# Bank of the turned row maxima and place of the second key product in the opening of a 16-head attention

**Trace summary.** The page is one execution under the profiler, slowest core; times in us unless marked ns, Lnnn a source line. Parts: engine busy times, 40 slices in busy tenths (PEclk is TensorE's granted clock), DMA queues, the critical chain, the costliest instruction groups (busy, mean ns, idle before and its releaser), DMA issues. The chain is left out here.

```text
span 574.4 us, 14386 instructions
## 1 busy us (share of the span) xinstructions
PE 508.1 (88%) x4673; PEld 338.5 (59%) x4673; DVE 428.3 (75%) x1165; ACT 396.2 (69%) x1109; POOL 288.9 (50%) x511
## 2 busy tenths in 40 slices
PE   5986889999999999999889999899999778779990
PEld 3664566666666666664345555555565545558880
DVE  3586888888888888885654577868677877898881
ACT  3444678778887888887566677677677646568980
POOL 0583773222222222111144355868687656379884
PEclk9998999999999999999999999999999989899996
DMA  8600799999997000000100000010123002425520
GB/s 346 275 1 3 211 301 297 291 292 290 300 299 189 0 0 0 1 2 0 38 1 2 2 2 2 30 38 31 47 69 137 29 30 80 127 90 150 142 78 11
DMA packets 48534, 60.76 MB, mean 106 GB/s; under 512 B 2488, under 2 KB 45509, under 8 KB 47574
## 3 DMA queue, kind: packets, MB, share of 16 engines
q1 hardware_dynamic: 45686, 53.59, 32.2%
q0 software_dynamic: 2784, 6.37, 3.2%
HBM read 18.30 MB, written 42.10 MB: 105 GB/s over the span
## 5 line engine op out<-in xcount | busy, mean ns | idle before, releaser
L1565 DVE TENSOR_REDUCE nm<-SC 128x8 f32<-128x1024 f32 x64 | 75.3, 1218 | 29.2 <-PE SC L1074 28.6
L1462 DVE TENSOR_REDUCE room_w<-SC 128x512 f32<-128x2048 f32 x32 | 73.3, 2290 | 14.2 <-PE SC L926 14.2
L2079 ACT ACTIVATE room_p<-ST 128x1024 f32<-128x1024 f32 x64 | 62.1, 1021 | 22.3 <-PE ST L1092 22.3
L600 POOL TENSOR_TENSOR spread<-parts,units 128x48 bf16<-128x48 bf16 x32 | 8.9, 277 | 124.2 <-DVE parts L1452 124.2
L1985 ACT ACTIVATE room_w<-room_w,shift 128x128 f32<-128x128 f32 x128 | 49.7, 390 | 16.8 <-DVE shift L1469 16.8
L1976 ACT ACTIVATE room_w<-ST,cv 128x128 f32<-128x128 f32 x128 | 36.5, 367 | 15.6 <-PE ST L941 15.6
L941 PEld LDWEIGHTS ST<-room_w 128*128 128x128 f32 x256 | 33.0, 191 | 16.9 <-issue 16.2
L797 POOL DMA_INDIRECT out<-room_v,id_r x39 | 39.5, 1013 | 6.9 <-issue 6.0
L895 PE MATMUL ST<-room_w 128*128 128x136 f32 x256 | 36.9, 289 | 6.7 <-ACT turned L2002 5.3
L1994 ACT ACTIVATE room_w<-room_w,inv 128x128 f32<-128x128 f32 x128 | 41.0, 409 | 2.4 <-DVE inv L1474 2.4
L636 POOL TENSOR_TENSOR ctx_t<-room_w 128x512 f32<-128x512 f32 x24 | 30.6, 1273 | 21.2 <-PE SC L926 21.2
(11 more groups left out here) (297 smaller groups left out, 1383.7 us busy)
## 6 DMA issues: line engine op xcount, KB each, us to landing
sorted_rows<-w SPq DMA_DIRECT2D x8, 4290.0 KB, 38.9
room_v<-sorted_rows SPq DMA_DIRECT2D x39, 130.0 KB, 2.1
x_t<-xT SPq DMA_DIRECT2D x2, 1024.0 KB, 8.1
ctx_t<-adj SPq DMA_DIRECT2D x1, 2048.0 KB, 16.6
room_w<-x SPq DMA_DIRECT2D x8, 256.0 KB, 3.0
room_w<-mask SPq DMA_DIRECT2D x1, 1536.0 KB
w<-weights SPq DMA_DIRECT2D x1, 1228.0 KB, 8.6
x_t<-w SPq DMA_DIRECT2D x1, 1032.0 KB, 4.8
```

The lines of the kernel that those rows point to most:

```text
L1462: dve.tensor_reduce(logit[:, :, :], SC[:, :, :].rearrange("p b (i m) -> p b m i", i=TYPES), AX_X, ALU.max)\
L1565: dve.tensor_reduce(nm[:, v % 2, 2 * PER_R * pair:2 * PER_R * (pair + 1)], SC[:, 2 * pair:2 * pair + 2, :].rearrange("p r (i n) -> p (r i) ...
L2079: act.activation(ex[:, v % 2, 2 * pair:2 * pair + 2, :], ST[:, 2 * pair:2 * pair + 2, :], ACT.Exp)\
```

**Timings so far.**

| what | value |
|---|---|
| median of 3 runs | 576.88 us (576.7 to 577.24) |
| the profiled execution: its time | 576.25 us |
| its span | 574.4 us |
| TensorE busy (PE) | 508.1 us, 88% |
| VectorE busy (DVE) | 428.3 us, 75% |
| ScalarE busy (ACT) | 396.2 us, 69% |
| GpSimd busy (POOL) | 288.9 us, 50% |
| mean granted TensorE clock | 0.978 |

**Task.**

```python
qkv = x @ wi.T + bi                       # x: (32, 128, 128), 16 heads of 8
q, k, v = (heads(t) for t in jnp.split(qkv, 3, axis=-1))
scores = jnp.einsum('bhqd,bhkd->bhqk', q, k) / jnp.sqrt(hd)
attn = jax.nn.softmax(scores, axis=-1)
o = jnp.einsum('bhqk,bhkd->bhqd', attn, v)
...
x = _layernorm(x + attn_out, ln1_g, ln1_b)
moe_out = _hier_moe(x, ...)
```

**Modification.** The turned maxima of batches 0 to 4 (GB is 4) go to bank 3 of ST instead of bank 2 of SC. Their transposes move ahead, right behind the wait for the previous batch's exponentials, and the last of the four turned-score products waits for the copy. Key product 1 and its output move from step -1 of the loop into the last round but one (`g == G - 2`). The gate's sums and folds move one step later, from u = -1 and 0 to u = 0 and 1. ScalarE's order in the loop is otherwise as it was.

```diff
-        MT = SC[:, 2, 0:GT // 2].bitcast(BF16)
+        MT, MT_FIRST = SC[:, 2, 0:GT // 2].bitcast(BF16), ST[:, 3, 0:GT // 2].bitcast(BF16)
+        tops_bank = lambda v: MT_FIRST if v <= GB else MT
@@ TensorE, rounds
                 if last_round and g == G - 2:
                     scores(0)
+                    pe.wait_ge(S("value_ready"), 1)
+                    key(1, X0)
@@ TensorE, turned_scores
                 for r in range(ROWS_R):
                     at = slice(STRIP * r, STRIP * (r + 1))
+                    if v <= GB and r == ROWS_R - 1:
+                        pe.wait_ge(S("mt_out"), v + 1)
                     pe.matmul(ST[:, r, :], k_s[at, g % 2, b * N:(b + 1) * N],
@@ TensorE, turn_tops
-                    mm = pe.transpose(MT[:, i * N:(i + 1) * N], nmp[:, v % 2, i, :], ident_h[:, :])
+                    mm = pe.transpose(tops_bank(v)[:, i * N:(i + 1) * N], nmp[:, v % 2, i, :], ident_h[:, :])
@@ TensorE, lower_banks_free
-                if u in (0, 1):
-                    pe.wait_ge(S("gate_consts"), 5 if u == 0 else 7)
+                if u in (1, 2):
+                    pe.wait_ge(S("gate_consts"), 5 if u == 1 else 7)
@@ TensorE, pieces
-                if b == 3 and far:
+                if b == 3 and far and later > 1:
                     key(later, Y0)
-                if u == -1:
+                if u == 0:
                     gate_sums()
-                if u == 0:
+                if u == 1:
                     gate_folds()
@@ TensorE, loop
                 pieces(u)
                 if batch(u):
                     pe.wait_ge(S("ex_ready"), 2 * u + 2)
+                if batch(u + 1) and u + 1 <= GB:
+                    if u < 0:
+                        pe.wait_ge(S("u_out"), STEPS + 1)
+                    turn_tops(u + 1)
...
                 if batch(u + LEAD):
                     pe.wait_ge(S("tops_ready"), 2 * (u + LEAD + 1))
-                if batch(u + 1):
+                if batch(u + 1) and u + 1 > GB:
                     turn_tops(u + 1)
@@ ScalarE, rounds
                     probabilities_out(s + 1)
+                if last_round and g == G - 2:
+                    key_out(1, X0)
@@ ScalarE, tops_turned
-                act.activation(rhs_m[:, v % 2, :], MT, ACT.Copy).then_inc(S("mt_out"), 1)
+                act.activation(rhs_m[:, v % 2, :], tops_bank(v), ACT.Copy).then_inc(S("mt_out"), 1)
@@ ScalarE, loop
-                if b == 3 and far and later > 0:
+                if b == 3 and far and later > 1:
                     key_out(later, Y0)
```

**Forecast.** No single engine was taken to be full where the change acts; the order of the work bounds it. The terms 0.45 + 0.1 + 0.65 - 0.1 = 1.1 us later gave 578.0 us, range 576.0 to 579.5.

**After the run.** The kernel needs nearly the same time, 0.46% more.

The changed kernel takes 578.23 us (median of 41 executions, 575.6 to 580.27) against 574.93 us for the kernel before beside it (41 executions). The ratio is 1.0046, with a 95% interval of 1.0034 to 1.0058: it is slower, by about 2.6 us (2.0 to 3.3). The two medians lie 3.30 us apart; the ratio on record, with its interval, is what the text goes by.

What follows compares the result with a forecast made beforehand.

Steps and rivals of the forecast that it cites:

- The key product lies bare in the last round, and the scores of batch 1 come 1.0 us later: Last round: the second key product delays the message product by its whole 1.1 us, batch 1's maxima by about 1.0 us.
- Gate sums and turn off the path of batch 0 are worth 0.5 to 0.6 us: Between batch 1's maxima and batch 0's turned scores: 0.5 to 0.6 us saved, leaving batch 0 0.4 to 0.5 us late.
- The gate arithmetic costs 0.1 us at batch 1: Batch 1: the turn (0.38 us) leaves the path, the gate sums' arithmetic on VectorE replaces it, 0.1 us more.
- Batch 2 loses 0.5 to 0.8 us, because the copy of the maxima stands behind that of the outputs: Batch 2: the last bank of turned scores waits for the maxima's copy, ending near 298.6 us; adds 0.5 to 0.8 us.
- Batches 3 and 4 are full of TensorE work of the same amount, so 0.1 us comes back: Batches 3 and 4: filled by TensorE work of unchanged amount, so 0.1 us of the delay is given back.

**Why the prediction was right in direction and less than half the size.**

The forecast was 1.1 us slower; the measured loss is about 2.6 us by the times of 41 executions of each kernel and, in one profiled execution of each, 2.93 us in the opening, from the scores of batch 0 to the exponentials of batch 5. **The main cause is the second key product in the last round but one.** Moving it alone into the kernel before made the exponentials of batch 5 2.25 us later and the kernel 1.0029 (1.0010 to 1.0048) times as long as the one before, at 576.89 us. Putting it back in the changed kernel made them 2.00 us earlier and took 576.15 us, which brought the ratio to the kernel before from 1.0046 to 1.0003 (0.9972 to 1.0034). It works in two ways: about 0.8 us by its own time on the path, and 1.2 us by the clock of TensorE. Most of the rest is the early turn of the maxima at batches 2 to 4: kept to batches 0 and 1, it made the stretch from batch 1 to batch 5 1.29 us shorter, and the kernel took 576.27 us (ratio 1.0008, 0.9985 to 1.0032). The times alone do not rank the two causes, since the intervals overlap; the distances in the traces do.

The granted clock averaged over a whole execution points the same way for the key product. With it alone moved into the kernel before, the mean of ten executions is 0.9750, against 0.9792 in 19 of the kernel before beside them (standard errors 0.0008 and 0.0007). For the filled stretch this mean shows nothing (0.9762 with a standard error of 0.0029), so the 1.2 us of the clock rest on the traces.

Step by step, with the loss of 2.93 us as its sum:

- *The key product lies bare in the last round, and the scores of batch 1 come 1.0 us later.* Right, a little oversized. They start 5.37 us behind those of batch 0 instead of 4.52 in the kernel with the product put back, 0.85 us later. At the exponentials of batch 5, with the clock held up by filler products in one kernel and the product put back in the other, the difference is 0.77 us (40.64 - 39.87).
- *Gate sums and turn off the path of batch 0 are worth 0.5 to 0.6 us.* Right: 0.63 us with the key product put back (10.16 - 9.53). Batch 0 was to be 0.4 to 0.5 us late in all; it is 0.23 with the idle stretch filled (10.39 - 10.16), and 0.61 in the changed kernel, where the clock adds 0.38.
- *The gate arithmetic costs 0.1 us at batch 1.* Right without the clock: the step from batch 0 to batch 1 is 5.36 instead of 5.23 us with the product put back, and 5.26 with the idle stretch filled.
- *Batch 2 loses 0.5 to 0.8 us, because the copy of the maxima stands behind that of the outputs.* Right in size: the step from batch 1 to batch 2 is 6.27 instead of 5.67 us, 0.60 more. With the early turn kept to batches 0 and 1 it was 5.82, so 0.45 are the early turn and 0.15 remain. That it is the place of the copy and not the turn's own time is not shown at this batch.
- *Batches 3 and 4 are full of TensorE work of the same amount, so 0.1 us comes back.* This step failed. They lose 0.84 us (6.73 and 5.94 us against 6.25 and 5.58). Equal work says nothing about its order: the copy of the maxima kept its place behind the copy of the outputs, and the last turned-score product, which had a free bank before, now waits for it. With the copy of the maxima put first on ScalarE, the stretch from batch 2 to batch 5 took 17.81 us instead of 18.71, and 17.88 before.
- *What the forecast did not have: the clock.* It noted that the key product had stood where TensorE waits anyway and took its leaving as free. But it was what kept the wait short. Without it TensorE is idle for 2.16 us instead of 1.30, the granted clock falls to 0.50, and the next scores take 2.00 instead of 1.06 us. Eight products that nobody reads in that stretch gave 1.23 us back at batch 5.

The sum: -0.63 + 0.13 + 0.60 + 0.84 = 0.94 us for bank, turn and gate, 0.77 us for the key product on the path and 1.23 us for the clock, together 2.94 us against 2.93 measured. Against the forecast, the clock is 1.23 us more and batches 3 and 4 are 0.94 more; batches 0 to 2, less late than forecast without the clock, take 0.34 back. That is the 1.83 us between 1.1 and 2.93. That the time of 578.23 us lies so close to the forecast of 578.0 is luck: the kernel before ran at 574.93 us beside it and not at the 576.88 us of its first three executions, from which the forecast had counted. With 574.93 the same 1.1 us would have given 576.0 us.

**What to carry to other kernels.**

Work that fills a wait on TensorE is not free to move away, even where the wait is for another engine: count what the lengthened idle stretch does to the clock of the matmuls behind it. Before an operation is issued earlier, follow its result to its reader: here the turn came early, but its copy kept its place in ScalarE's order, and the buffer that the copy frees was now needed by the next stage. Where executions vary by more than the effect, measure from a mark inside the kernel just ahead of the change, and time both kernels side by side.

**What the runs showed of the hardware.**

In this kernel, whose TensorE is busy for 89% of the span, the granted clock halved behind idleness of 2.16 us, and sometimes behind less. In all four profiled executions with the key product in the rounds and nothing in its old place, TensorE was idle for 2.16 us and the next scores took 1.89 to 2.01 us. Where that idleness was 1.3 us or less at this place (before, 1.30; key product put back, with or without the early turn kept to two batches, 1.21; filled, 0.43) they took 1.06 or 1.07 us. Between these it is not settled by the length alone: behind the wait at batch 1 of 1.41 us the clock stayed in one execution, and behind 1.42 and 1.62 us it fell in two others. The clearest case is batch 29, far behind the change, where TensorE waits 1.36 or 1.37 us for the row maxima in all eight kernels. In four of the eight profiled executions the weighted sum behind it took 1.93 or 1.94 us, in the other four 1.08; in the kernel before and in the changed one:

```profile
467.47 1.93 PE L1111 MATMUL SC<-room_p,room_w 128*32 128x128 f32 x32 [1.37 <-DVE nm L1565]
...
468.49 1.08 PE L1116 MATMUL SC<-room_p,room_w 128*32 128x128 f32 x32 [1.36 <-DVE nm L1574]
```

The moment of a fall varies, too. Behind the same wait of 2.16 us, three kernels with the same instructions up to there (the changed one, the one with the early turn kept to batches 0 and 1, and the one with ScalarE's copy of the maxima put first) took 1.33, 1.14 and 1.75 us for the turned scores of batch 0, whose exponentials then started 10.77, 10.39 and 11.19 us behind the start of its scores. The Trainium skill says that the moment of the switch to the full clock varies from run to run of one kernel (TensorE: Matmul & The Clock Gate, section "Part 1: The HAM clock gate (the "warmup" mystery)"); these executions show the same of the switch down. How often it happens over many executions is not known, since only one execution of each kernel was profiled.
